# Turns of B, scores and gates: from 128 x 128 on TensorE to 32 x 32 blocks on VectorE, placed by DMA

**Profile.** How to read it: one execution, slowest core, us unless ns; L and a number is a source line. 1 busy time by engine, 2 the same in 40 slices (tenths; PEclk the granted TensorE clock), 3 DMA queues, 4 the chain that set the end, 5 groups by cost and what they waited for, 6 DMA issues and landing times.

```text
span 1397.5 us, 25324 instructions
## 1 busy us (share of the span) xinstructions
PE 1378.5 (99%) x10184; PEld 1111.6 (80%) x10184; DVE 855.3 (61%) x1418; ACT 453.1 (32%) x665; POOL 72.2 (5%) x134
## 2 busy tenths in 40 slices
PE   6999999999999999999999999999999999999999
PEld 5787787877877878778778778888888888888887
DVE  4882743635616537355269687666777666777664
ACT  4545334333343253333444422212222212222211
POOL 2200102002002011020000000000000000000000
PEclk9999999999999999999999999999999999999999
DMA  7215424143352153331447766666666666666651
GB/s 264 99 45 180 139 99 143 48 166 106 108 174 84 52 187 110 121 123 63 170 141 267 280 220 233 209 212 225 225 228 220 219 210 225 221 231 228 211 207 61
DMA packets 157683, 236.02 MB, mean 169 GB/s; under 512 B 9982, under 2 KB 120446, under 8 KB 156030
## 3 DMA queue, kind: packets, MB, share of 16 engines
q1 hardware_dynamic: 153118, 231.31, 47.7%
q0 software_dynamic: 3840, 1.97, 0.5%
q10 hardware_dynamic: 608, 1.11, 0.2%
HBM read 156.76 MB, written 77.59 MB: 168 GB/s over the span
## 4 chain that ended last, share of the span: by engine, by line
PE 95%; DVE 2%; ACT 1%; issue 1%; SPq 1%; DMA 0%; DVEq 0%; ACTq 0%
PE bank_a L1194 25%; PE chain_a L1233 24%; PE bank_bc L1194 19%; PE chain_c L1233 12%; PE chain_b L1233 6%; PE bank_bc L1127 4%; PE bank_bc L1145 4%; ACT b L588 1%; DMA w_f<-in_L_ffn_A 0%; DVE p L908 0%; DVE op L934 0%; DVE io L945 0%; DVE b L839 0%; ACT w L619 0%; PE bank_bc L1153 0%
## 5 line engine op out<-in xcount | busy, mean ns | idle before, releaser
L1233 PE MATMUL chain_a<-w,op 128*128 128x512 f32 x1536 | 364.5, 389 | 2.3 <-DVE io L945 1.6
L1194 PE MATMUL bank_a<-slot,w 128*128 128x512 f32 x1536 | 362.4, 392 | 0.4 <-ACT w_f L563 0.4
L1233 PEld LDWEIGHTS chain_a<-w,op 128*128 128x128 f32 x1536 | 287.9, 188 | 63.3 <-DVE io L945 2.4
L1194 PEld LDWEIGHTS bank_a<-slot,w 128*128 128x128 f32 x1536 | 285.4, 188 | 61.4 <-issue 1.4
L1194 PE MATMUL bank_bc<-slot,w 128*128 128x512 f32 x1152 | 268.4, 391 | 0.0
L1194 PEld LDWEIGHTS bank_bc<-slot,w 128*128 128x128 f32 x1152 | 215.1, 188 | 50.7 <-issue 6.5
L1233 PE MATMUL chain_c<-w,op 128*128 128x512 f32 x768 | 184.5, 389 | 0.0
L1233 PEld LDWEIGHTS chain_c<-w,op 128*128 128x128 f32 x768 | 144.1, 188 | 29.9
L945 DVE TENSOR_TENSOR io<-chain_a,io 128x512 f32<-128x512 f32 x128 | 88.2, 689 | 119.1 <-PE chain_a L1233 118.9
L668 ACT ACTIVATE op<-p 128x512 fp32r<-128x512 f32 x96 | 57.1, 627 | 303.1 <-DVE p L908 240.4
L772 DVE TENSOR_TENSOR slot<-b,slot 128x1024 fp32r<-128x1024 f32 x32 | 39.2, 1224 | 183.8 <-ACT slot L595 183.8
(11 more groups left out here) (69 smaller groups left out, 906.2 us busy)
## 6 DMA issues: line engine op xcount, KB each, us to landing
x_in<-in_x SPq DMA_DIRECT2D x64, 512.0 KB, 4.6
p<-h_dram SPq DMA_DIRECT2D x32, 1024.0 KB, 7.8
gt<-g_dram SPq DMA_DIRECT2D x256, 128.0 KB
io<-in_x SPq DMA_DIRECT2D x32, 1024.0 KB, 5.3
out<-io SPq DMA_DIRECT2D x31, 1024.0 KB, 3.9
h_dram<-out_t SPq DMA_DIRECT2D x96, 256.0 KB, 2.1
h_dram<-out_u SPq DMA_DIRECT2D x8, 1024.0 KB, 5.0
b_stage<-in_L_ffn_B SPq DMA_DIRECT2D x8, 512.0 KB, 4.1
```

The costliest lines, as they stand in the source:

```text
L1194: last = nc.tensor.matmul(up_bank(j, m), w7[j][:, a, c, m * P:(m + 1) * P], o[:, b, c % 2, :], start=(first and c == 0 and i == 0), stop=( ...
L1233: last = nc.tensor.matmul(chain_of(q, j), o[:, a, kt, :], w[:, b, kt, :], start=(first and kt == 0 and i == 0), stop=(kt == HK - 1 and i = ...
```

**Timings so far.**

| what | value |
|---|---|
| median of 3 | 1399.8 us |
| profiled execution | 1399.2 us, its span 1397.5 us |
| TensorE matmuls (PE) | 1378.5 us busy, 99% |
| VectorE (DVE) | 855.3 us, 61% |
| ScalarE (ACT) | 453.1 us, 32% |
| GpSimd (POOL) | 72.2 us, 5% |
| chain that ended last | PE 95%, DVE 2%, ACT 1%, issue 1% |
| transposes of B on PE (L1103) | x64, 9.8 us busy, mean 272 to 279 ns |
| transposes of scores (L1153) | x32, 4.8 us busy, mean 273 ns, idle before 1.1 us |
| transposes of gates (L1205) | x32, 4.8 us busy, mean 272 ns |
| granted TensorE clock | full in all of the 40 slices |

**Reference program.**

```python
# x [128, 64, 1024]; one of 16 condition matrices [64, 64] for each item
y = einsum('bct,bcd->bdt', x, weights[condition])
xf = y.reshape(-1, 1024)                 # 8192 rows
scores = xf @ Wr.T                       # 64 experts
top_vals, top_idx = top_k(scores, 16)
G = zeros.at[rows, top_idx].set(softmax(top_vals))
h = einsum('nd,krd->nkr', xf, A)         # rank 16: 1024 columns
out = einsum('nkr,kdr->nd', h * G[:, :, None], B) * 2.0
return x + out
```

**Patch.**

`turn_b`, `turn_scores` and `turn_gates` run on VectorE as transposes in blocks of 32 x 32. The order across blocks is made by DMAs: `load_rows` copies the scores' blocks within SBUF, and the stores of B and of the gates to DRAM become four DMAs each. `order_b` on GpSimd, the evictions `b_evict` and `gates_out` on ScalarE, and 128 TensorE transposes are gone. The factor 2.0 moves from B to the gates. In the sync queue the store of B goes ahead of the loads of batches 2 and 3. Batch `k = 1` of a round uses the banks of the scores.

```diff
@@ sync
             def store_b(n):
-                sp.wait_ge(bt_out, 2 * n + 2)
-                sp.dma_start(bt_dram[n % 2, n // 2, :, :], b_out[:, :]).then_inc(bt_stored, 16)
+                sp.wait_ge(bt_out, n + 1)
+                for i in range(QS):
+                    sp.dma_start(bt_dram[n % 2, n // 2, :, i * 2 * P:(i + 1) * 2 * P]
+                                 .rearrange("(b l) d -> l b d", l=Q),
+                                 turned_quarter(b_turned, i).rearrange("l b p j -> l b (p j)")
+                                 ).then_inc(bt_stored, 16)
+            def load_rows(q):
+                sp.wait_ge(s_turned, q + 1)
+                for gi in range(2):
+                    for e in range(2):
+                        for half in range(2):
+                            sp.dma_start(turned_quarter(rows2, 2 * gi + half)[:, e, :, :],
+                                         turned_quarter(turned, 2 * gi + e)[:, half, :, :]
+                                         ).then_inc(rows_in, 16)
...
                 store_u(q)
                 if more:
+                    store_b(q + 1)
                     load_x(q + 1, 2)
                     load_x(q + 1, 3)
                     store_gates(q)
...
                 if more:
-                    store_b(q + 1)
                     load_x(q + 1, 4)
@@ vector
+            def turn_scores(r):
+                dve.wait_ge(s_out, r + 1)
+                nc.vector.transpose(turned[:, :, :, :].rearrange("p h b l -> p (h b l)"), sg0[:, :]
+                                    ).then_inc(s_turned, 1)
+            def turn_gates(q):
+                dve.wait_ge(topk, 2 * STEPS * (q + 1))
+                dve.wait_ge(s_turned, q + 1)
+                nc.vector.transpose(sg0[:, :].rearrange("p (e b l) -> p b e l", e=2, l=Q),
+                                    gates_n[:, :, :].rearrange("p b (e l) -> p b e l", e=2)).then_inc(g_turned, 1)
+            def turn_b(n):
+                dve.wait_ge(b_landed, 16 * (n + 1))
+                nc.vector.transpose(b_turned[:, :, :, :].rearrange("p b l j -> p j b l"),
+                                    b_stage[:, :, :].rearrange("p k (j r) -> p j k r", r=R)).then_inc(bt_out, 1)
...
+                    if j == 4:
+                        turn_gates(q)
                     if j in ADDED:
                         for m in range(HK):
                             add_out(p, m)
+                    if more and j == 4:
+                        turn_b(q + 1)
@@ tensor, condition(r, k)
                 if k == 0 and r > 0:
                     pe.wait_ge(t_add, 12 * (r - 1) + 8 + 2)
-                elif n > 0:
-                    pe.wait_ge(y_kept, n)
+                elif k == 1 and r > 0:
+                    pe.wait_ge(t_add, 12 * (r - 1) + 8 + 4)
+                elif k > 1:
+                    pe.wait_ge(y_kept, n if k > 2 else n - 1)
...
-                            last = nc.tensor.matmul(bank_bc[fs, h, (c * TILES + t) * C:(c * TILES + t + 1) * C],
+                            last = nc.tensor.matmul(bank_bc[fs, y_bank(k) + h, (c * TILES + t) * C:(c * TILES + t + 1) * C],
@@ tensor, the order
-                        if j == 1 and m == 0:
-                            scores_by_rows(q)
                         if more and j == 5 and m == 3:
                             condition(q + 1, 0)
-                            turn_b(q + 1, 0)
-                            turn_gates(q)
                             condition(q + 1, 1)
                         if more and j == 6:
-                            if m == 0:
-                                turn_b(q + 1, 1)
-                            elif m == 1:
+                            if m == 1:
                                 condition(q + 1, 2)
```

More of the change, by code:

```diff
@@ L37, in conditioned_moe_kernel @@
     TOP = 8
+    Q = 32
+    QS = P // Q
     HK = MC // 2
@@ L53, in conditioned_moe_kernel @@
     w_dram = nc.dram_tensor("w_dram", [4, P, HK, BANK], F32, kind="Internal").ap()
-    g_dram = nc.dram_tensor("g_dram", [K, NG, 2, 2 * P], F32, kind="Internal").ap()
+    g_dram = nc.dram_tensor("g_dram", [2, Q, NG, 2, 2 * P], F32, kind="Internal").ap()
     with ExitStack() as ctx:
@@ L79, in conditioned_moe_kernel @@
                 b_stage = sb(s_ctx, "b_stage", [P, KPM, P])
-                b_order = sb(s_ctx, "b_order", [P, DC, KPM, R])
+                b_turned = sb(s_ctx, "b_turned", [P, QS, Q, DC])
             s1 = sb(u_ctx, "s1", [P, HK, G])
@@ L91, in conditioned_moe_kernel @@
             sg0 = sb(u_ctx, "sg0", [P, BANK])
-            with ExitStack() as o_ctx:
-                b_out = sb(o_ctx, "b_out", [P, D])
-            rows2 = sb(u_ctx, "rows2", [P, 2, TILES, K])
+            turned = sb(u_ctx, "turned", [P, 2, 2 * TILES, Q])
+            rows2 = sb(u_ctx, "rows2", [P, 2, 2 * TILES, Q])
             rest = sb(u_ctx, "rest", [P, TILES, K])
             below = sb(u_ctx, "below", [P, TILES, K])
-            gates_n = sb(u_ctx, "gates_n", [P, 2, TILES, K])
+            gates_n = sb(u_ctx, "gates_n", [P, 2 * TILES, K])
             ginv = sb(u_ctx, "ginv", [P, TILES])
@@ L147, in conditioned_moe_kernel @@
         s_out = sem("s_out")
-        st_ps = sem("st_ps")
-        rows_out = sem("rows_out")
+        s_turned = sem("s_turned")
+        rows_in = sem("rows_in")
         b_landed = sem("b_landed")
-        b_ordered = sem("b_ordered")
-        bt_ps = sem("bt_ps")
         bt_out = sem("bt_out")
@@ L171, in conditioned_moe_kernel @@
         exp_done = sem("exp_done")
-        gt_ps = sem("gt_ps")
-        gt_out = sem("gt_out")
+        g_turned = sem("g_turned")
         gt_stored = sem("gt_stored")
@@ L249, in batch_split, with y_bank, conditioned, turned_quarter @@
             return slot(PROD * r + pair // 2, pair % 2)
-        def conditioned(i):
-            return bank_bc[:, 0:2, i * TILES * C:(i + 1) * TILES * C].rearrange("p h (t q) -> p t h q", t=TILES)
+        def y_bank(k):
+            return 2 if k == 1 else 0
+        def conditioned(k, i):
+            return bank_bc[:, y_bank(k):y_bank(k) + 2, i * TILES * C:(i + 1) * TILES * C
+                           ].rearrange("p h (t q) -> p t h q", t=TILES)
+        def turned_quarter(a, i):
+            return a[i * Q:(i + 1) * Q]
         def by_item(a):
@@ L334, in load_b_tiles @@
                 sp.wait_ge(y_ps, STEPS8 * (q + 1))
-                sp.wait_ge(bt_stored, 16 * (2 * kt + 2))
+                sp.wait_ge(bt_stored, 16 * QS * (2 * kt + 2))
                 sp.dma_start(b32[:, :, :], bt_dram[:, kt, :, :].rearrange("w p d -> p w d")).then_inc(bk_landed, 16)
@@ L358, in store_gates @@
             def store_gates(q):
[L360 to L364, removed]
+                sp.wait_ge(g_turned, q + 1)
+                for gi in range(2):
+                    for half in range(2):
+                        sp.dma_start(g_dram[:, :, 2 * q + gi, half, :].rearrange("e l t -> l e t"),
+                                     turned_quarter(sg0, 2 * gi + half).rearrange("l (e t) -> l e t", e=2)
+                                     ).then_inc(gt_stored, 16)
             def load_down_weights(j):
@@ L372, in load_down_weights @@
                     which, half = {B11: (0, 0), B21: (1, 0), B22: (1, 1)}[w]
-                    sp.wait_ge(bt_stored, 16 * 2 * HK)
+                    sp.wait_ge(bt_stored, 16 * QS * 2 * HK)
                     src = bt_dram[which, :, :, half * BANK:(half + 1) * BANK].rearrange("k p d -> p k d")
@@ L382, in spread_gates @@
                 g, half = q // 2, q % 2
-                sp.wait_ge(gt_stored, 32 * (q // 4 + 1))
+                sp.wait_ge(gt_stored, 16 * QS * (q // 4 + 1))
                 if q < 2:
@@ L389, in spread_gates @@
                 for m in range(MC):
-                    src = g_dram[m * KPM:(m + 1) * KPM, g, half, :]
+                    k = m * KPM
+                    src = g_dram[k // Q, k % Q:k % Q + KPM, g, half, :]
                     sp.dma_start(gt[q % 2][:, m, :], src.unsqueeze(1).broadcast_to([KPM, R, 2 * P])
@@ L466, in _ @@
                     load_down_weights(0)
+                load_rows(q)
                 for m in range(HK):
@@ L531, in _ @@
                                     base=0, pattern=[[-1, P]], channel_multiplier=1).then_inc(consts, 1)
[L533 to L540, removed]
             pool.wait_ge(cond_in, 16)
             load_cond_weights(pool, 0, 1, range(TILES))
-            order_b(0)
             for r in range(1, UPAIRS):
@@ L549, in _ @@
                     load_cond_weights(pool, r, gi, range(TILES))
-                order_b(r)
         @block.scalar
@@ L565, in a_evict @@
                                      ACT.Copy).then_inc(a_out[0], 1)
[L567 to L577, removed]
             def keep(r, k):
@@ L587, in keep @@
                 for i in range(2):
-                    last = nc.scalar.activation(by_item(y_block(*BATCH[r][k])[:, i, :]), conditioned(i), ACT.Copy)
```

(73 more changed lines are left out.)

**Estimate beforehand.** The prediction took TensorE, busy 99% of the span, to bound the kernel. 16.6 us removed less 4 us of waits for the third batch's load leaves 12.6 us: 1387 us, range 1381 to 1395.5.

**Outcome.** The kernel needs nearly the same time, 0.29% more.

The change makes the kernel slightly slower: 1403.67 us median of 15 runs (1395.67 to 1410.19) against 1399.66 us before, ratio 1.0029 with a 95% interval of 1.0019 to 1.004. The runs after the change spread over 14.5 us, those before over 3 us. The profiled execution took 1404.64 us, its span is 1402.9 us.

The account below looks back on a forecast made before the run.

Parts of the forecast that it names:

- What the change removes: On TensorE's path: 14.9 us at seven changes of round, plus round 0 and the last gates, 16.6 us in all.
- The second batch in other banks: At each of seven changes of round, using the scores' banks removes two waits before the second batch, 1.25 us.
- The turns on VectorE: About three more VectorE passes a round, 0.7 to 1.2 us each, cost nothing because VectorE waits for TensorE there.
- The load for the third batch: Sync queue: B's store delays this load 1.4 to 3.2 us; TensorE's wait 0.5 us, 4 us in seven rounds.
- The clock: TensorE's granted clock: the prediction names no such term and counts no time for it.
- The way in which the time could end slower: Third and fourth batches' loads delayed, each round waiting over 2.8 us: 24 us lost, 1407 us; chance of slower 0.04.

**Why the prediction was wrong, and what was right in it.**

The main cause of the outcome: the 512 KB store of B was put into the sync queue ahead of the load for the third batch of the next round, and TensorE, which came about 1.9 us earlier than before, waited for that load at all seven changes of round, 18.7 us in sum. Three of these waits were followed by a lower clock, which cost 4.9 us more. With that store alone put back into its old place the kernel took 1384.5 us in place of 1403.67 us (1399.57 us before the change).

- **What the change removes: right, and about 2 us too low.** The forecast was 16.6 us off TensorE's path. With the store out of the way, ahead of the store of out_u, the kernel took 1384.09 us, 15.5 us less than before, and in its trace the down products, which follow the eight rounds, start at 765.22 us and not at 781.75: 16.5 us earlier, with 2.0 us of waits in the rounds still in it. So some 18.5 us left the path.
- **The second batch in other banks: right, a little less than forecast.** 1.25 us in seven rounds was 8.8 us; with the store out of the way and one pair of banks for both batches the kernel took 1391.78 us in place of 1384.09, so the banks are worth 7.7 us. The gap was 1.36 us there, 9.5 us in seven rounds, and the 2.0 us of waits for the load vanish behind it.
- **The turns on VectorE: right that they cost nothing.** They stand where VectorE would wait for TensorE; the scores' took 704 ns, the gates' 712 ns, against a forecast of 0.7 to 1.2 us each. B's took 2154 ns, well over that, and the 18.5 us came off the path all the same.
- **The load for the third batch: the step that failed.** The prediction named it as the sore point. It had the load land at 207.4 us, 3.2 us ahead of TensorE (210.62), let the store delay it by 1.4 to 3.2 us, and took a wait of 0.5 us a round, 4 us in all. The delay came out as forecast: counted from the issue of the store of out_u, the load landed at 6.46 us before (issue at 0.36, 6.1 to land) and at 9.48 us after (issue at 3.84, 5.64 to land). That is 3.0 us; over the seven rounds it was 2.0 to 3.5 us, 2.8 in the mean. The margin was not there. The 5.3 us to landing were the median of six loads of that stretch; this one took 6.1 us, 6.4 in the mean of the seven rounds. TensorE needed it at 8.88 us before and at 6.97 us after, so 2.4 us of margin were left (2.1 in the mean), not 3.2, and the gain itself spent 1.9 of them: nearly all of the delay became a wait. And 0.5 us stood for a delay of 2.0 us, low in the forecast range, without a reason given. The waits were 2.16 to 3.74 us, 2.7 in the mean. Of the 2.2 us that the forecast missed in each round, about 1.1 are the landing, 0.8 the delay and 0.2 the earlier arrival of TensorE. The load was issued late because the four issues, right behind the 1 MB store of out_u, held the queue for 3.43 us (1.78 us with nothing ahead of them).
- **The clock: a term put at nothing.** In three of the seven rounds the wait was followed by a granted clock at the lower level, and the three pieces of work behind it (third batch, first scores, fourth batch) took 5.37, 5.43 and 5.51 us in place of 3.81: 4.9 us in sum. Waits of 18.7 less 2.0 us, and these 4.9 us, make 21.6 of the 22.0 us by which the down products start later after the change (787.20) than with the store out of the way (765.22).
- **The way in which the time could end slower** was the right one: waits for the loads over 2.8 us a round, with 1407 us. TensorE waited for the third batch's load alone, not for the fourth's. The waits averaged 2.7 us and the clock added 0.7 us a round. Its chance of 0.04 was too small for a load whose margin was 2.4 us before the change, with 1.9 us of that spent by the gain itself and a 512 KB transfer put in front of it.

The store's place decides, as shown by two places that both take nearly all of the waits away: its old place behind this load (1384.5 us) and the place ahead of the store of out_u (1384.09 us). How the delay divides between the number of issues and the bytes is shown only in part: with the store as a single DMA of the same bytes, left in front of the load, the kernel took 1397.08 us and kept 12.6 of the 18.7 us of waits, so the larger part does not need the four issues. That kernel leaves B's rows in another order, with the same amount of work.

**What to carry to other kernels.**

When a change takes work off the busiest engine, every load that this engine meets next must land earlier by the same amount: write down for each its issue, its landing and the engine's arrival, and subtract. Take the landing of that very load, here 6.1 us behind a 1 MB store, and not a median over loads that stand elsewhere in the queue, here 5.3. A store that nobody waits for belongs where the queue is empty or behind the loads that someone waits for; here moving one line, which issues the four pieces, turned 4 us lost into 15 us gained. A transfer's time is to be read for the queue in front of it, not from where it stood alone.

**What the runs showed of the hardware.**

The time after the change varied from run to run, and the granted clock with it. The fastest run, 1395.67 us, had a mean clock of 1.000, the slowest, 1410.19 us, of 0.992; every run without the long waits had 1.000. As an estimate, 0.8% of 1400 us is 11 of the 14.5 us of spread. Even the run at 1.000 was 11.6 us slower than the kernel with the store out of the way (1384.09 us), so the clock is not what most of the loss comes from. The length of the wait did not decide alone whether the clock fell: after 2.26, 2.56 and 3.74 us it did, after 2.16, 2.48, 2.49 and 2.99 us it did not. The Trainium skill, "TensorE: Matmul & The Clock Gate", Part 1, names two levels, 1.2 and 2.4 GHz; the granted clock of 0.50 from 210 to 212 us, behind the wait of 2.56 us, agrees. It also says that the number of matmuls at the lower clock at a kernel's start differs from run to run; the mean clocks of 0.992 to 1.000 show such a difference here, at waits inside the kernel.

A turn in 32 x 32 blocks cost VectorE about as much as an addition over the same elements where its blocks lie in order (704 ns for 128 x 512, the addition 691 ns), but B's, which reads and writes with strides, took 2154 ns for 128 x 1024, where a subtraction takes 1220 ns. It cost nothing that shows in the time, with VectorE busy for 62% of the span.
